# A two-layer graph network on one core: a third group of gathers by single rows, issued from ScalarE, layer 0 in another order, and node stages with operands in PSUM

**Profiler page.** The page is one execution under the profiler, slowest core; times in us unless marked ns, Lnnn a source line. Parts: engine busy times, 40 slices in busy tenths (PEclk is TensorE's granted clock), DMA queues, the critical chain, the costliest instruction groups (busy, mean ns, idle before and its releaser), DMA issues.

```text
span 8304.2 us, 109846 instructions
## 1 busy us (share of the span) xinstructions
PE 5283.9 (64%) x15268; PEld 2641.4 (32%) x15268; DVE 3566.8 (43%) x4606; ACT 1761.8 (21%) x2866; POOL 6169.9 (74%) x6478
## 2 busy tenths in 40 slices
PE   6777777777777777777325555555555555555551
PEld 4333333333333333333212222223232222233220
DVE  5555555555555555555623333333333333333333
ACT  2111111111111111111112222222222222222220
POOL 3777777777777777777777777777777777777776
PEclk9955555555555555555555555555555555555555
DMA  2333333333333333333213333333333333333332
GB/s 81 94 94 93 94 93 94 94 93 94 94 94 94 94 94 94 94 94 94 50 50 81 81 81 81 80 80 81 80 80 82 80 82 80 80 80 80 80 80 51
DMA packets 497589, 700.33 MB, mean 84 GB/s; under 512 B 163754, under 2 KB 165540, under 8 KB 496776
## 3 DMA queue, kind: packets, MB, share of 16 engines
q10 hardware_dynamic: 260202, 463.11, 16.6%
q0 software_dynamic: 206784, 212.16, 14.7%
q1 hardware_dynamic: 30046, 20.29, 0.9%
HBM read 373.79 MB, written 321.17 MB: 84 GB/s over the span
## 4 chain that ended last, share of the span: by engine, by line
POOL 54%; issue 22%; PE 10%; DMA 10%; DVE 3%; ACTq 1%; ACT 1%; POOLq 0%; DVEq 0%; SPq 0%
POOL got_sb L391 47%; DMA got_sb<-node_table,idx_sb 9%; PE psum L657 7%; POOL sq_sb L391 3%; POOL agg_sb L404 1%; POOL agg_sb L419 1%; POOL first_rows L412 1%; DVE msg_sb L905 1%; PE psum L688 1%; DMA sq_sb<-node_table,idx_sb 1%; PE psum L677 1%; PE psum L635 0%; DVE idx_sb L884 0%; DVE hid_sb L832 0%; ACT hid_sb L510 0%
## 5 line engine op out<-in xcount | busy, mean ns | idle before, releaser
L391 POOL DMA_INDIRECT got_sb<-node_table,idx_sb x5488 | 5204.1, 948 | 1798.9 <-issue 1579.7
L657 PE MATMUL psum<-ident,got_sb 128*128 128x128 f32 x2744 | 764.9, 434 | 1715.3 <-DMA got_sb<-node_table,idx_sb 1715.3
L688 PE MATMUL psum<-hid_sb,W2e_sb 128*128 128x512 f32 x782 | 811.5, 1141 | 723.9 <-DVE hid_sb L832 723.9
L657 PEld LDWEIGHTS psum<-ident,got_sb 128*128 128x128 f32 x2744 | 490.7, 217 | 2310.6 <-DMA got_sb<-node_table,idx_sb 2165.1
L1020 DVE TENSOR_TENSOR_SCAN held_sb<-psum,held_sb,eT_sb 128x512 f32<-128x512 f32 x390 | 500.2, 1282 | 1442.0 <-ACT eT_sb L574 1442.0
L657 PE MATMUL psum<-ident,run_sb 128*128 128x128 f32 x3128 | 820.6, 417 | 2.1 <-DVE run_sb L1039 2.1
L391 POOL DMA_INDIRECT sq_sb<-node_table,idx_sb x674 | 636.2, 944 | 205.4 <-issue 196.8
L684 PE MATMUL psum<-attr_sb,W1e_sb 64*128 64x512 f32 x782 | 783.2, 1102 | 0.7 <-DVE agg_sb L840 0.7
L786 PE MATMUL psum<-act_sb,W_sb 128*128 128x512 f32 x782 | 748.5, 1061 | 0.1
L1027 DVE TENSOR_TENSOR hid_sb<-held_sb,psum 128x512 f32<-128x512 f32 x391 | 268.8, 688 | 1108.8 <-PE psum L657 1108.8
L476 ACT ACTIVATE rows_sb<-psum 128x512 f32<-128x512 f32 x782 | 459.9, 588 | 1135.8 <-PE psum L657 1135.8
(11 more groups left out here) (129 smaller groups left out, 4500.9 us busy)
## 6 DMA issues: line engine op xcount, KB each, us to landing
scan_rows<-rows_sb ACTq DMA_DIRECT2D x782, 256.0 KB, 2.1
sq_sb<-node_table SPq DMA_DIRECT2D x12032, 0.2 KB
first_rows<-zeros ACTq DMA_DIRECT2D x391, 256.0 KB
held_in<-first_rows ACTq DMA_DIRECT2D x391, 256.0 KB, 2.8
got_sb<-node_table,idx_sb POOLq DMA_INDIRECT x5488
attr_sb<-in_attr_streams ACTq DMA_DIRECT2D x391, 128.0 KB
seg_sb<-same_row ACTq DMA_DIRECT2D x1564, 1.0 KB
sq_sb<-node_table,idx_sb POOLq DMA_INDIRECT x674, 2.5
```

The lines of the kernel that those rows point to most:

```text
L391: pool.indirect_dma_start(gathered_into(k, m)[:, c * D:(c + 1) * D], None, table, bass.IndirectOffsetOnAxis(ap=idx_sb[k][:, s * J + j:s * ...
L657: last = pe.transpose(bank[b][:, j * P:(j + 1) * P], rows(j), ident[:, :])
L688: pe.matmul(bank[1][:, :], W2e_sb[:, :], hid_sb[:, :], start=True, stop=True).then_inc(e_mm, 1)
```

**Timings so far.**

| what | value |
|---|---|
| time, median of 3 runs | 8309.86 us (8301.77 to 8310.14) |
| the profiled execution's own time, and its span | 8305.97 us, 8304.2 us |
| busy: GpSimd, TensorE, VectorE, ScalarE | 6169.9, 5283.9, 3566.8, 1761.8 us |
| chain that ended last | POOL 54%, issue 22%, PE 10%, DMA 10%, DVE 3% |
| GpSimd in layer 0, 1000 to 3500 us | 1993 gathers |
| GpSimd in layer 1, 5000 to 7500 us | 2003 gathers |

**Reference program.**

```python
h = maximum(layernorm(x), 0)
x_t = leaky(h @ W1n + b1n) @ W2n + b2n                 # node MLP
e_t = leaky(edge_attr_32 @ W1e + b1e) @ W2e + b2e      # edge MLP, slope 0.1
agg = segment_sum(x_t[src] * e_t * dp_scale, dst)      # layer 0
x = x + layernorm(h + agg * res_w) * gamma + beta
h = maximum(layernorm(x), 0)
m = relu(concat([h[dst], h[src] - h[dst]]) @ W1 + b1) @ W2 + b2
out = segment_max(m, dst); out = where(isfinite(out), out, 0)   # layer 1
return x + out
```

**Change tried.** Tile 11 of a round joins tiles 7 and 15: GpSimd issues seven gathers for it, and ScalarE fetches the other 128 rows with single-row DMAs, 8 or 12 in each of the fourteen tiles before, in both layers, for 23 rounds each. Its buffer is the memory of the segment mask, whose rows lie in DRAM in a form that one DMA loads for a tile instead of two. In layer 0 the first half of the edge MLP, the mask and the histogram of the tile before come ahead of the wait for the gather. In the node stages ScalarE computes the squares, and row constants, plan columns and (in stage 1) statistics lie in PSUM.

```diff
-    X_AT = (U // 2 - 1, U - 1)
+    X_AT = (7, 11, 15)
+    ACT_X = 1
+    ACT_STEPS = {12: (0, 12), 13: (12, 8), 14: (20, 8), 15: (28, 12), 0: (40, 8), 1: (48, 8), 2: (56, 12), 3: (68, 8), 4: (76, 8),
+                 5: (84, 12), 6: (96, 8), 7: (104, 8), 8: (112, 8), 9: (120, 8)}
...
+        sum_ps, sd_ps = bank[6][0:NP, 0:CH], bank[6][0:NP, CH:2 * CH]
+        gamma_ps, beta_ps, seam_ps = [bank[6][0:NP, 40 + i * D:40 + (i + 1) * D] for i in range(3)]
+        span_ps, coef_ps = [bank[6][0:NP, 256 + i * NC:256 + (i + 1) * NC] for i in range(2)]
+        low_ps, any_ps = coef_ps, bank[5][0:NP, 0:NC]
...
-        got_x = [sq_sb[:, i * J * 2 * D:(i + 1) * J * 2 * D] for i in range(2)]
+        got_x = [sq_sb[:, 0:SC], same_sb[:, 0:2 * SC].bitcast(F32), sq_sb[:, SC:2 * SC]]
...
# ScalarE
+            def squares(ch, dve_sem, d0, sq_sem):
+                act.wait_ge(dve_sem, d0 + 3)
+                act.activation(blocks(sq_sb, 0), blocks(h_sb, ch * CH), ACT.Square).then_inc(sq_sem, 1)
...
-                for s in range(2):
-                    act.dma_start(seg_sb[k][s:s + 1, :], same_row[bass.ds(t * SC + s * SEAM, SC)].rearrange("(a n) -> a n", a=1)).then_inc(landed[k], 16)
+                act.dma_start(seg_sb[k][0:2, :], seg_rows[:, bass.ds(t * SC, SC)]).then_inc(landed[k], 16)
+
+            def fetch_rows(t, i, m, table, idx_landed, used, landed):
+
+                target = i + 1 if m >= X_AT[ACT_X] else i
+                if isinstance(i, int) and (target == 0 or target * U + X_AT[ACT_X] >= ST):
+                    return
+                if m == X_AT[ACT_X]:
+                    act.dma_start(row_idx[ACT_X][:, :], hw_src[bass.ds(target * 3 + ACT_X, 1), :]).then_inc(idx_landed[ACT_X], 16)
+                if m not in ACT_STEPS:
+                    return
+                first, n = ACT_STEPS[m]
+                if first == 0:
+                    act.wait_ge(idx_landed[ACT_X], target * 16)
+                    act.nop(nofuse=True)
+                    act.wait_ge(used, t)
+                    act.nop(nofuse=True)
+                _, vals = nc.values_load_multi_w_load_instructions(
+                    row_idx[ACT_X][0:1, first:first + n], engines=[mybir.EngineType.Activation],
...
+                for r in range(n):
+                    p = first + r
+                    act.dma_start(got_x[ACT_X][p:p + 1, (HT - 1) * D:HT * D], table[bass.ds(vals[r], 1), :]).then_inc(landed[ACT_X][p * 2 // P], 16)
...
             def layer0(t, u, k, i, m, last=False):
+                if not last:
+                    edge_hid(t + 1)
+                    if within(t + 3):
+                        load_attr(t + 3, 1 - k)
+                fetch_rows(t, i, m, node_table, row_idx_in, xT_done, rows_in)
                 if since(t, 1):
                     rows_copy(t - 1, u + k - 1, 1 - k, back_done, stored, rows_ready)
                     rows_store(t - 1, 1 - k, scan_rows, stored, rows_ready)
...
                 if not last:
-                    edge_mlp(t + 1)
-                    if within(t + 3):
-                        load_attr(t + 3, 1 - k)
+                    edge_out(t + 1)
...
                 act.activation(msg_sb[:, :], bank[5][:, :], ACT.Identity, bias=b2_sb[:, :]).then_inc(m_ready, 1)
+                fetch_rows(t, i, m, node_table1, row1_idx_in, bT_done, rows1_in)
...
# TensorE
             def layer0(t, u, k, i, m, last=False):
+                if not last:
+                    edge_hid(t + 1, u + k, 1 - k)
+                pe.wait_ge(seg_in[k], u * 16 + 16)
+                if since(t, 1):
+                    pe.wait_ge(run_done, t)
+                mask(sel01, 4, k).then_inc(mask_done, 1)
+                if since(t, 1):
+                    histogram(t - 1, HT)
                 gather_done(got_in, got_x_in, rows_in, u, k, i, m)
                 if since(t, 2):
                     pe.wait_ge(msg_done, t - 1)
                 transpose_rows(2 + k, gathered(k, m)).then_inc(xT_done, 1)
                 if since(t, 1):
                     back(t - 1, 1 - k, run_done, rows_ready, back_done)
-                pe.wait_ge(seg_in[k], u * 32 + 32)
-                if since(t, 1):
-                    pe.wait_ge(run_done, t)
-                mask(sel01, 4, k).then_inc(mask_done, 1)
                 if not last:
-                    edge_mlp(t + 1, u + k, 1 - k)
-                histogram(t, H_LAST if last else HT)
+                    edge_out(t + 1)
...
# VectorE: norm_chunk takes the statistics' tiles as arguments; stage 1 passes sum_ps and sd_ps
-                V.tensor_tensor(blocks(sq_sb, 0), hc, hc, ALU.mult).then_inc(dve_sem, 1)
                 beside()
-                dve.wait_ge(dve_sem, D0 + 4)
+                dve.wait_ge(sq_sem, squared)
                 V.tensor_reduce(stat_sum[:, :], blocks(sq_sb, 0), AX_X, ALU.add).then_inc(dve_sem, 1)
...
             def layer0(t, u, k, i, m, last=False):
+                if not last:
+                    edge_hidden(t + 1)
...
-                if not last:
-                    edge_hidden(t + 1)
+                if since(t, 1):
+                    add_counts(t - 1)
...
-                    link(V.tensor_tensor(blocks(sq_sb, 0), over_d(span_plan, c0), over_c(seam_row), ALU.mult))
+                    link(V.tensor_tensor(blocks(sq_sb, 0), over_d(span_plan, c0), over_c(seam_ps), ALU.mult))
...
-                    link(V.tensor_tensor(ag, ag, over_d(coef_plan, c0), ALU.mult))
+                    link(V.tensor_tensor(ag, ag, over_d(coef_ps, c0), ALU.mult))
...
-                    link(V.tensor_tensor(hc, hc, over_c(gamma_row), ALU.mult))
+                    link(V.tensor_tensor(hc, hc, over_c(gamma_ps), ALU.mult))
...
-                    link(V.tensor_tensor(hc, hc, over_c(beta_row), ALU.add))
+                    link(V.tensor_tensor(hc, hc, over_c(beta_ps), ALU.add))
...
-                link2(V.tensor_tensor(sq, over_d(span_plan, c0), over_c(seam_row1), ALU.mult))
-                link2(V.tensor_tensor(sq, sq, over_d(low_plan, c0), ALU.add))
+                link2(V.tensor_tensor(sq, over_d(span_plan, c0), over_c(seam_ps), ALU.mult))
+                link2(V.tensor_tensor(sq, sq, over_d(low_ps, c0), ALU.add))
...
-                link2(V.tensor_tensor(sq, sq, over_d(any_plan, c0), ALU.mult))
+                link2(V.tensor_tensor(sq, sq, over_d(any_ps, c0), ALU.mult))
```

More of the change, by code:

```diff
@@ L49, in build @@
     FULL, TAIL = ST // U, ST % U
-    X_AT = (U // 2 - 1, U - 1)
+    X_AT = (7, 11, 15)
+    ACT_X = 1
+    ACT_STEPS = {12: (0, 12), 13: (12, 8), 14: (20, 8), 15: (28, 12), 0: (40, 8), 1: (48, 8), 2: (56, 12), 3: (68, 8), 4: (76, 8),
+                 5: (84, 12), 6: (96, 8), 7: (104, 8), 8: (112, 8), 9: (120, 8)}
     PLAIN_ODD = [m for m in range(1, U, 2) if m not in X_AT]
-    assert P % ROWS_PER_LOAD == 0 and TAIL <= X_AT[0] and FULL >= 3
+    assert P % ROWS_PER_LOAD == 0 and TAIL <= X_AT[0] and FULL >= 3 and U == 16 and SE // HC < P - 1
     H_LAST = HC - HT * (ST - 1)
@@ L62, in build @@
     first_rows = nc.dram_tensor("first_rows", (2 * SE + P * NC, D), F32, kind="Internal").ap()
-    same_row = nc.dram_tensor("same_row", (E,), BF16, kind="Internal").ap()
+    seg_rows = nc.dram_tensor("seg_rows", (2, SE), BF16, kind="Internal").ap()
     with ExitStack() as ctx:
@@ L93, in build @@
         prev_sb = sb("prev_sb", [P, 1], I32)
-        same_sb = sb("same_sb", [P, HC], BF16)
+        same_sb = sb("same_sb", [P, HC + HC % 2], BF16)
         hi_sb = sb("hi_sb", [P, HC], BF16)
@@ L139, in build @@
         got_sb = [sb(f"got_sb{i}", [P, J * 2 * D]) for i in range(2)]
-        got_x = [sq_sb[:, i * J * 2 * D:(i + 1) * J * 2 * D] for i in range(2)]
-        row_idx = [sb(f"row_idx{i}", [1, P], I32) for i in range(2)]
+        got_x = [sq_sb[:, 0:SC], same_sb[:, 0:2 * SC].bitcast(F32), sq_sb[:, SC:2 * SC]]
+        row_idx = [sb(f"row_idx{i}", [1, P], I32) for i in range(3)]
         attr_sb = [sb(f"attr_sb{i}", [2 * EA, SC]) for i in range(2)]
@@ L162, in build @@
         prep_step, same_stored, iota_ready = sem("prep_step"), sem("same_stored"), sem("iota_ready")
-        n0_dve, n0_act = sem("n0_dve"), sem("n0_act")
+        n0_dve, n0_act, n0_sq = sem("n0_dve"), sem("n0_act"), sem("n0_sq")
         n0_tp, n0_hT, n0_mm1, n0_lin, n0_hid, n0_mm2, n0_xt = [sem("n0_" + s) for s in ("tp", "hT", "mm1", "lin", "hid", "mm2", "xt")]
@@ L170, in build @@
         zeroed = sem("zeroed")
-        got_x_in, row_idx_in, rows_in = sems("got_x_in"), sems("row_idx_in"), [sems(f"rows_in{b}") for b in range(2)]
+        got_x_in, row_idx_in, rows_in = sems("got_x_in", 3), sems("row_idx_in", 3), [sems(f"rows_in{b}") for b in range(3)]
         hid_lin = sem("hid_lin")
@@ L179, in build @@
         ext_in, ext1_in = sems("ext_in", NCH), sems("ext1_in", NCH)
-        n1_dve, n1_act = sem("n1_dve"), sem("n1_act")
+        n1_dve, n1_act, n1_sq, psum_rows = sem("n1_dve"), sem("n1_act"), sem("n1_sq"), sem("psum_rows")
```

(127 more changed lines are left out.)

8 lines of the change are left out of this document (1 added, 7 removed).

**Outcome.** The edit saved 0.86% of the run time.

The changed kernel takes 8237.75 us (median of 4 runs, 8231.01 to 8240.98) beside 8308.79 us before: ratio 0.9914, 95% interval 0.9901 to 0.9927, about 71 us less. Its profiled execution took 8240.98 us with a span of 8239.2 us, 65.0 us under the span before.

The account below looks back on a forecast made before the run. GpSimd's gathers were taken to bound both layers, and GpSimd to set the end in the node stages too. Savings 57 (gathers) + 27 (node stages) + 5 (start) - 3 (seams) = 86 us gave 8224 us, range 8190 to 8262.

Parts of the forecast that it names:

- A gather is worth its whole period: Both layers: GpSimd's gathers run back to back, so 46 gathers taken away save 1.248 us each, 57 us.
- this very collision: Node stages: GpSimd's extractions collide with VectorE operations whose operands all lie in SBUF; excess 23 and 12 us.
- The price of rows on ScalarE: ScalarE's single-row DMAs: 0.45 us each as on SyncE, so a tile's 8 or 12 rows take 3.6 or 5.3 us.
- Nothing counted for the new order of layer 0: Layer 0: TensorE's new order shortens the stretch behind the gather, which did not hold GpSimd up; counted as nothing.
- The fit: ScalarE, layer 1: own 4.5 us plus rows gives 8.1 or 9.8 us per tile, within about 9.9 on average.
- The way to slower that the prediction named: ScalarE: a row costs 0.8 us with index loads, 0.9 ms in 48 rounds, near 9150 us; slower at all 0.09.
- Node stages: Stages 1 and 2: fewer VectorE operations purely from SBUF save about 18 and 5 us, some 4 at the scatter.
- The step that fell short is the last: Stage 2 extraction: 4 of 7 colliding VectorE operations per chunk stay, so about 5 us of 12 is saved.
- Start and seams: Start: squares leaving VectorE save perhaps 5 us of the first wait; small costs at the seams, 3 us.

**Why the prediction was right, and where 15 us of it went.**

The time fell by 71 us where 86 were forecast, inside the range. The main cause is the one forecast: GpSimd's indirect gathers run back to back through both layers, and ScalarE's single-row DMAs took 46 of them from it. With ScalarE's rows taken out alone the kernel was 49 us slower; in layer 1, 23 gathers were worth 28.5 us, 1.24 us each against 1.25 forecast.

**A gather is worth its whole period.** Right in layer 1 (26.6 us less between the profiles). In layer 0 the step failed: it counted 23 gathers at 28.7 us and took the length of the others as given, but the layer gained 11.5 us. Its remaining gathers grew from 0.9516 to 0.9572 us in the mean, 2931.9 / 3081 and 2927.0 / 3058, which over 3058 gathers is the missing 17 us. The cause is the leaky step of the edge MLP on VectorE, which reads its operands from SBUF alone: a gather that begins early inside it is held up. Gathers held up to over 1.02 us (0.94 is usual) went from 65 to 133. With that step reading one operand from PSUM alone, 4 were left and the kernel was 29 us faster than the changed one. The new order of layer 0 is not what made them so many: with it and without ScalarE's rows there were 81, with the rows and the order as it was before there were 217. Behind the first 150 us, 73 gathers began in the first 0.56 us of a leaky step before the change, 85 with the new order alone, 159 with the rows too. Why the rows bring the step and the gathers together was not tested. The prediction had named this very collision for the node stages and did not ask where else VectorE works from SBUF alone, though 61 of the 65 gathers held up before the change began inside the leaky step.

**The price of rows on ScalarE.** Right: 0.40 us a row against 0.45 taken from SyncE, or 0.43 with the 0.44 us ahead of the first of twelve. In a tile of layer 1 with 12 rows ScalarE is done 9.75 us after the tile's start, 9.8 forecast, and then waits for VectorE; GpSimd never waits for more than its own issue there.

**Nothing counted for the new order of layer 0.** No gain by itself: with the order new and no rows fetched by ScalarE, layer 0 takes 3872.9 us against 3870.9 before. But with the rows placed as they were tried, behind the edge MLP, the old order does not hold them: the kernel took 8808 us, 578 us more than the changed one. ScalarE's rows came on top of its 2.89 us wait for TensorE, a tile with eight rows took 11.0 us where GpSimd needs about 9.8, and GpSimd waited for indices up to 6.4 us at a time. The fit was reckoned on layer 1 alone. The way to slower that the prediction named, a row that costs ScalarE 0.8 us, had the right place, a ScalarE that is full, but looked for the cause in the price of a row instead of in the order of the work around it.

**Node stages.** Mechanism right and shown: with only the operands of the two stages put back into SBUF the kernel was 28 us slower, the first extraction going from 131.9 to 152.5 us. Between the profiles the three stretches gained 16.1, 4.0 and 1.9 us, 22 where 18, 4 and 5 were forecast (the 4, for the scatter, rested on no row shown). The step that fell short is the last: it priced the collisions by the number of operations left, but in that extraction 16 gathers held up (30 before) lost 0.63 us each instead of 0.40. The Trainium skill, page "SBUF — State Buffer", section "Who interferes with whom", says that a VectorE instruction with two SBUF inputs contends with a GpSimd instruction that reads SBUF. The trace agrees: a gather, which reads its indices from SBUF, that starts 0.04 us into a 1.49 us operation of that kind takes 2.26 us instead of 0.94.

**Start and seams.** The first gather starts 3.3 us earlier, 5 were forecast; the 3 us put down for the seams did not come, the seam behind layer 0 is 1.6 us shorter.

By the profiles the sum is 38 us in the two layers (57 forecast from the rows), 22 from the node stages (27), 3 at the start (5) and 2 at the seams (-3): 65 us of span. That one profile of the changed kernel is 9 us longer in layer 0, and 3 in layer 1, than another execution with the same layers. Of the 9 us, 6 lie in 133 gathers held up instead of 112; no run explains why the two differ.

**What to carry to other kernels.**

Where an engine runs back to back, handing one of its instructions to an engine with room gives its whole period; but place the new work inside a wait that the receiving engine has anyway, and move the order around it first if there is none. While GpSimd gathers, give VectorE's two-operand instructions one operand in PSUM: in the node stages the instruction was no longer for it, and gathers that began inside it were no longer held up. Look for such instructions in all stages, because a change elsewhere can bring more gathers into them: here the rows on ScalarE did, and took back part of their own gain.

**What the runs showed of the hardware that was not expected.**

A gather held up by VectorE ends at a fixed distance behind VectorE's operation: in two pairs of the node stage and one of layer 0 it started 0.04, 0.11 and 0.35 us into an operation whose operands all lie in SBUF, took 2.26, 2.20 and 1.15 us, and ended 0.81, 0.82 and 0.81 us behind that operation. All 61 gathers of layer 0 that the leaky step held up before the change ended 0.81 to 0.82 us behind it. Undisturbed a gather takes 0.94 us, so nearly all of that time comes after VectorE's operation has ended.

TensorE became less busy, which gains nothing where GpSimd sets the end. In a thousand us of layer 0, from 1000 to 2000 us, its busy time fell from 757 to 650 us with about the same number of matmuls (2128 and 2142), and the mean granted clock over full speed rose from 0.51, close to the 1.2 GHz level, to 0.61, a mix of 1.2 and 2.4 GHz:

```profile
1000.00:2000.00 1000.00, 756.98 (x2128) 360.23 (x2126) 515.18 (x710) 199.71 (x304) 757.14 (x797) 0.51 0.35 94
```

before, and after (columns: stretch, its length, busy us and count of PE, PEld, DVE, ACT, POOL, granted clock, DMA share, GB/s):

```profile
1000.00:2000.00 1000.00, 650.36 (x2142) 340.85 (x2141) 500.24 (x715) 195.70 (x306) 757.16 (x797) 0.61 0.35 95
```

GpSimd issued 797 gathers in both. With the new order and no rows from ScalarE the figures are 643 us and 0.61, so the rows are not the reason.
